# Six transfers in place of three for the first sequence's queries and keys

## The diff under test

Unit 0's queries and keys are moved by transfers of their own: three for the queries, issued by SyncE once the queries are parted, and three for the keys, issued by ScalarE once the keys are parted, each of half the bytes of one before. The step `A pack 0` stands later in the order, just ahead of `A max 0 0`. Units 1 to 3 and stage B are as they were.

```diff
 ORDER = """
-W split 0 | W busy 0 | A pack 0 | A in 0 | W load 0 | W busy 1 | W split 1 | A qk 0 0 | W busy 2 | A in 1 | A qk 0 1
-A qk 1 0 | A qk 1 1 | W bias 0 | W split 2 | A in 2 | A v 0 | A in 3 | W load 1 | A max 0 0 | A max 0 1 | A max 0 2
+W split 0 | W busy 0 | A in 0 | W load 0 | W busy 1 | W split 1 | A qk 0 0 | W busy 2 | A in 1 | A qk 0 1 | A qk 1 0
+A qk 1 1 | W bias 0 | W split 2 | A in 2 | A v 0 | A in 3 | W load 1 | A pack 0 | A max 0 0 | A max 0 1 | A max 0 2
...
 # SyncE
-                if step == "pack":
+                at = (s, step, *args)
+                if at == ("A", "pack", 0):
+                    sp.wait_ge(scaled[0], 1)
+                    sp.wait_ge(parted[0], 1)
+                    for part, half in enumerate((0, 1, 0)):
+                        sp.dma_start(qk[0][part:P:LANES, :, 0, :], qs[0][:, 0, half, :]).then_inc(packed["A"][0], 16)
+                elif step == "pack":
...
 # ScalarE
+                if at == ("A", "pack", 0):
+
+                    act.wait_ge(scaled[0], 2)
+                    act.wait_ge(parted[1], 1)
+                    for part, half in enumerate((0, 0, 1)):
+                        act.dma_start(qk[0][part:P:LANES, :, 1, :], qs[0][:, 1, half, :]).then_inc(packed["A"][0], 16)
...
 # TensorE
-                        pe.wait_ge(packed[s][u], 16 * PARTS)
+                        pe.wait_ge(packed[s][u], 16 * PARTS * (2 if (s, u) == ("A", 0) else 1))
```

## What the kernel has to compute

```
x: 32 sequences x 256 tokens x 128 channels, 16 heads of 8 channels
x = layernorm(x + proj(attention(rope(x @ qkv_w.T + qkv_b))))      # stage A, no mask
h = x + proj(causal_attention(ln(x) * ln1))                         # stage B
h = h + moe(ln(h) * ln2)    # stage M: 8 experts, the best 2 weighted, all computed
out = layernorm(x + h)
```

## The kernel as it stood

| what | us |
|---|---|
| median of 3 runs (195.86 to 197.55) | 197.0 |
| the profiled execution's own time | 197.73 |
| its span on the slowest core | 196.0 |
| TensorE busy (82% of the span) | 160.5 |
| VectorE busy (84%) | 164.3 |
| ScalarE busy (59%) | 116.2 |
| GpSimd busy (62%) | 121.5 |

### One profiled run, no edit

How to read it: one execution, slowest core, us unless ns; L and a number is a source line. 1 busy time by engine, 2 the same in 40 slices (tenths; PEclk the granted TensorE clock), 3 DMA queues, 4 the chain that set the end, 5 groups by cost and what they waited for, 6 DMA issues and landing times.

```text
span 196.0 us, 4991 instructions; the slowest of 8 cores (192.5 to 196.0 us)
## 1 busy us (share of the span) xinstructions
PE 160.5 (82%) x2009; PEld 103.9 (53%) x2009; DVE 164.3 (84%) x297; ACT 116.2 (59%) x182; POOL 121.5 (62%) x149
## 2 busy tenths in 40 slices
PE   8639998889989999789989998898999959939000
PEld 6426554344354454554445445667998947939000
DVE  7495989999999987999998976879994674899594
ACT  3212048677788786965878778999739263930000
POOL 2099284802206105377786757986999999957952
PEclk9995599999999999999999999999999997999855
DMA  5702212204203211302110000000000000000011
GB/s 82 213 19 76 84 54 61 80 1 135 62 1 116 76 35 48 92 20 80 31 56 6 1 4 1 3 0 3 2 3 0 3 0 3 0 2 3 0 54 54
DMA packets 12089, 7.67 MB, mean 39 GB/s; under 512 B 1953, under 2 KB 11938, under 8 KB 12066
## 3 DMA queue, kind: packets, MB, share of 16 engines
q1 hardware_dynamic: 11778, 7.02, 12.7%
q10 hardware_dynamic: 288, 0.33, 0.7%
HBM read 3.61 MB, written 0.52 MB: 21 GB/s over the span
## 4 chain that ended last, share of the span: by engine, by line
DVE 37%; PE 27%; POOL 16%; issue 7%; ACT 7%; DMA 4%; POOLq 0%; ACTq 0%; DVEq 0%
DVE mx L812 9%; PE psum L666 8%; DVE mx L815 7%; POOL tmp L467 5%; PE psum L622 4%; POOL hid L426 4%; PE psum L650 4%; DMA pt<-in_w_a 3%; DVE hid L867 3%; DVE z L743 3%; ACT pt L523 3%; PE psum L548 3%; PE psum L626 3%; POOL odds L460 2%; PE psum L553 2%
## 5 line engine op out<-in xcount | busy, mean ns | idle before, releaser
L523 ACT ACTIVATE pt<-psum 128x1024 f32<-128x1024 f32 (+1 forms) x64 | 56.4, 914 | 9.0 <-PE psum L650 8.3
L812 DVE TENSOR_REDUCE mx<-psum 128x4 bf16<-128x1024 f32 x32 | 37.3, 1217 | 1.0 <-PE psum L622 1.0
L815 DVE TENSOR_REDUCE mx<-psum 128x6 bf16<-128x768 f32 x32 | 29.5, 952 | 4.4 <-PE psum L626 4.3
L666 PE MATMUL psum<-pt,v 128*32 128x256 f32 (+1 forms) x512 | 30.4, 358 | 0.8 <-ACT pt L523 0.8
L447 POOL TENSOR_TENSOR rstd<-ve,halfc 128x2 f32<-128x2 f32 (+1 forms) x11 | 10.0, 907 | 31.1 <-DVE ve L835 29.5
L436 POOL TENSOR_SCALAR_AFFINE_SELECT pt<-pt 128x512 f32<-128x512 f32 x32 | 21.0, 672 | 11.1 <-ACT pt L523 10.5
L548 PE MATMUL psum<-xs,w1s 128*128 128x256 f16 x192 | 24.4, 285 | 2.2 <-ACT hid L541 2.2
L548 PE MATMUL psum<-w2s,hid 128*128 128x128 f16 x384 | 22.3, 219 | 3.6 <-DVE hid L867 3.6
L622 PE MATMUL psum<-qk 31*128 31x256 f16 (+1 forms) x256 | 23.1, 267 | 1.3 <-ACT pt L523 0.7
L548 PEld LDWEIGHTS psum<-w2s,hid 128*128 128x128 f16 x384 | 21.6, 98 | 4.3 <-issue 3.4
L540 ACT ACTIVATE hid_f<-psum 128x1024 f32<-128x1024 f32 x16 | 16.4, 1028 | 12.2 <-POOL hid L426 9.2
(11 more groups left out here) (112 smaller groups left out, 268.1 us busy)
## 6 DMA issues: line engine op xcount, KB each, us to landing
qk<-qs SPq DMA_DIRECT2D x24, 128.0 KB, 2.2
hid_f<-in_w SPq DMA_DIRECT2D x8, 128.0 KB, 2.6
tmp<-in_w SPq DMA_DIRECT2D x8, 128.0 KB, 2.7
xin<-in_x SPq DMA_DIRECT2D x4, 128.0 KB, 5.7
out<-z SPq DMA_DIRECT2D x3, 128.0 KB, 1.8
ropes<-in_rope SPq DMA_DIRECT2D x1, 256.0 KB, 5.0
qk<-mt SPq DMA_DIRECT2D x16, 4.0 KB
pt<-in_w_a ACTq DMA_DIRECT2D x1, 192.0 KB, 6.5
```

The costliest lines, as they stand in the source:

```text
L523: act.activation(pt[pt_at[at] % PT_SLOTS][:, :, 0:n], src, ACT.Exp, scale=SCALE).then_inc(a_free, 1)
L666: last = pe.matmul(ps[32 * j:32 * j + 32, start:T], v[u][:, kt, 2 * (J * (q // 2) + j) + q % 2, :], probs, start=kt == 0 and q % 2 == 0, s ...
L812: dve.tensor_reduce(mx[u][:, 1:3, heads], ps[:, :].rearrange("p (h t n) -> p t h n", t=TILES, h=2), AX.X, ALU.max).then_inc(d_free, 1)
L815: dve.tensor_reduce(mx[u][:, :, heads], blocks, AX.X, ALU.max).then_inc(d_free, 1)
```

## On the chip

The kernel now needs 1.7% more time.

The changed kernel took 200.21 us (median of 4 runs, 199.27 to 200.98), the kernel before 197.08 us (4 runs, 195.86 to 197.55): slower by 3.1 us, a ratio of 1.0167 with a 95% interval of 1.0131 to 1.0204.

What follows compares the result with a forecast made beforehand. The prediction took a serial opening as the bound, first scores waiting for the first sequence's packed queries and keys: 197.0 + 3.9 (later scores) + 0.6 (clock) - 0.3 (absorbed by later waits) = 201.2 us, range 199.0 to 203.2.

Steps and rivals of the forecast that it cites:

- the cost of TensorE's clock: TensorE after the new hole: longer idling keeps its granted clock at the lower level, partly hidden behind VectorE, plus 0.6 us.
- Where ScalarE reaches the keys: ScalarE's program: keys made by 12.9 us stand behind the fourth sequence's input copy (17.62, 0.38 us long), reached at 18.0.
- The time from issue to scores: Keys' transfers on ScalarE: three issues of about 0.6 us, 2.2 us from last issue to landing, at 21.4 us.
- The delay of the scores: First score products on TensorE: start moves from 17.5 to 21.4 us, plus 3.9 us.
- The delay of VectorE: Reductions behind the first scores: engines keep their order, so they move with the scores, plus 3.9 us.
- The way to no change: TensorE back at 2.4 GHz at the scores: products about 2.7 us faster, end near 198.2 us; within 1% chance 0.09.
- Little slack behind: After the opening: VectorE busy 8.00 of 8.00 us, so later waits may absorb only 0.3 us.
- The early queries buy nothing: Queries' transfers on SyncE: may leave at about 12.2 us and land early, which gains nothing.
- the 0.7 us that the transfers had to spare: Kernel before, first scores: last transfer lands near 16.8, weight load at 17.51 released by VectorE; about 0.7 us spare.

## Looking back

### Why the prediction was right, and where its sizes were off

The main cause: the keys' transfers were put on ScalarE behind copies that wait for TensorE, so keys that were ready at 11.72 us were issued at 16.48, the first scores started 3.42 us later on one and the same core (16.42 and 19.84 us), and what follows made good only 0.3 us of it at once and 0.08 us later. With the same six transfers issued by ScalarE ahead of those copies the kernel took 196.84 us; with the three whole transfers of before, issued by ScalarE at the late place, it took 200.46 us. The kernel before took 197.05 us beside them, the change 200.21 us. The direction and this cause were forecast; one step, the cost of TensorE's clock, failed.

- **Where ScalarE reaches the keys: held in mechanism, 0.3 us too late in size.** The prediction let ScalarE issue at the end of its copy for the fourth sequence. The trace has the issue 0.07 us after that copy's start (16.41 and 16.48): the issue didn't wait for the copy to finish. On five of the eight cores it is even 0.03 to 0.05 us ahead of the copy's start. That ScalarE came to the keys only after its earlier steps is what the Trainium skill says of it, in "PSUM — Partial Sum Buffer", section "Engine vs sequencer instructions": "ScalarE/VectorE/GpSimdE queues are strict FIFO". The trace agrees for all steps ahead but the last copy, beside which the issue started: 4.76 us lie between finished keys and their first issue.
- **The time from issue to scores: 3.4 us forecast, 3.36 measured.** Three issues of 0.6 us, and 1.97 us from the last issue to landing. With three whole transfers from the same place it was 3.71 us. The delay of the scores was 3.42 us where 3.9 were expected: 0.31 us of the difference is the copy's length, above, and 0.11 us is that core 1 came to this stretch so much sooner in the execution after.
- **The delay of VectorE: the same 3.9 us forecast as for the scores, 3.13 measured** (first reduction at 17.35 and 20.48). A term was missed here. Before, VectorE was busy with the fourth sequence's subtraction until 17.43 and began the reductions 0.93 us after the scores' start; after, it stood idle and began after 0.64 us. So 0.3 us of the hole had been VectorE's own work and wasn't lost.
- **The clock: this step failed.** The prediction added 0.6 us because a longer idle time should keep TensorE at its lower level (1.2 GHz). On core 1 the lower level did last longer, but its end only moved along with the work. Windows of core 1 (window, its length, then busy time and instructions of TensorE, its weight loads, VectorE, ScalarE and GpSimd; then the granted clock, the DMA share and GB/s), before:

```profile
19.00:20.00 1.00, 1.00 (x8) 0.50 (x5) 1.00 (x2) 0.00 (x0) 0.92 (x2) 0.52 0.06 16
20.00:21.00 1.00, 1.00 (x11) 0.90 (x10) 1.00 (x2) 0.00 (x0) 0.02 (x1) 1.00 0.00 0
```

and after:

```profile
18.00:19.00 1.00, 0.00 (x0) 0.00 (x0) 0.00 (x0) 0.00 (x0) 0.92 (x2) 0.50 0.25 73
...
23.00:24.00 1.00, 1.00 (x9) 0.81 (x8) 1.00 (x2) 0.00 (x0) 0.00 (x0) 0.79 0.02 6
24.00:25.00 1.00, 1.00 (x11) 0.83 (x9) 1.00 (x1) 0.00 (x0) 0.00 (x0) 1.00 0.00 0
```

  The clock came back near 20 us before and between 23 and 24 after, about as much later as the work. The products that ran at the lower level were nearly the same: the twelve of the third sequence's queries and keys behind the scores took 1.77 us before and 1.80 after. On this core the extra cost was nil, not 0.6 us: the hole fell wholly into a stretch at the lower level, so it cost no fast time.

  The other cores differ, and the prediction had read core 7, where the same products took 2.74 us before. Here are these products on core 7 after the change:

```profile
22.21 1.95 PE L560 MATMUL psum<-xs,wa 128*128 128x256 f16 x12
```

  and on core 2, before and after:

```profile
19.21 1.85 PE L548 MATMUL psum<-xs,wa 128*128 128x256 f16 x12
21.66 2.74 PE L560 MATMUL psum<-xs,wa 128*128 128x256 f16 x12
```

  So core 7 gained from the clock and core 2 lost. From the start of the copy for the fourth sequence to VectorE's last instruction, core 7 took 2.2 us longer than before and core 2 4.0 us; the mean over the eight cores is 3.1. The products took 2.74 us on four cores before and on three after. No extra cost of the clock shows in the mean of these two executions.

  The way to no change that the prediction named, the clock back at 2.4 GHz when the scores start, didn't come about: on core 1 the clock stood at 0.50 through the hole and for three more microseconds.
- **Little slack behind: held.** 0.3 us was allowed for; on core 1 the last instruction of VectorE was 3.06 us late where the reductions had been 3.14 late, so 0.08 us was taken up.
- **The early queries buy nothing: held.** They left 0.86 us sooner, and the scores were released by the keys.

By the terms measured on core 1 the sum is 197.1 + 3.1 = 200.2 us, against 201.2 predicted and 200.21 measured. That it meets the measured time so closely is in part luck: the time is that of the slowest core, and in single executions the cores differ from this shift by up to a microsecond either way. The direction came from the right cause; the microsecond between forecast and measurement is 0.8 of VectorE's delay and 0.6 of the clock, less 0.2 for slack that wasn't there and 0.1 for the kernel before, which measured 197.1 and not 197.0.

### What to carry to other kernels

A transfer waits for whatever stands ahead of it in the program of the engine that issues it, not only for its data: before moving a transfer to another engine's queue, look up when that engine gets to this place and what it waits for there. Half the bytes in each transfer saved 0.35 us here from issue to use; the place cost 3.4 us. And where several inputs are needed together, only the last one counts.

### What the runs showed of the hardware that was not expected

With other transfers in flight the landings took longer. Where the six half transfers were issued early, SyncE's three (the queries) at 11.60 us and ScalarE's three (the keys) at 12.34, followed by SyncE's small loads from 13.55 on, one of ScalarE's landed 3.12 us after its issue; in the changed kernel, on the same queue with no other transfer near it, it was 1.97 us. From the start of the keys' issues to the scores it was 4.62 us (12.34 to 16.96) instead of 3.36. With all six on SyncE, and the small loads ahead of them, it was 3.27 us (13.67 to 16.94), so the scores started at the same time to 0.02 us, though SyncE began the keys 1.3 us later. The Trainium skill states of such issues in "DMA: Bandwidth & Descriptors", section "Issuing engines are not separate DMA queues": issues from several engines run on the same 16 DMA engines and interleave, and only the time to initiate them is saved. These runs agree that the second queue brought no more than earlier issues, and here even that was gone at the scores. Whether the queries' transfers or the small loads held up the keys wasn't tried.

The wait for the packed tile also differs between cores of one execution. In the kernel before, core 0 waited 0.54 us for the transfers at the scores while core 1 didn't wait for them at all. The clock differs there: on core 0 it was still at its full level until about 16 us and the two input copies of ScalarE started 0.67 us apart, while on core 1 it had fallen between 13 and 14 us and they started 1.06 us apart. So the 0.7 us that the transfers had to spare on core 7 before the change were not there on every core.
